# A transformer decoder layer: self-attention by products of its weights, another order of three engines' work, and key scaling moved from POOL to VectorE

## The edit

The weights of self-attention are multiplied ahead of the pipeline: G = Wq Wk^T and H = Wv Wo, by transposes and products on TensorE, kept side by side as `gh_w` in high and low halves. For each tile one projection to 512 columns gives U = xn G and W = xn H; the scores are U xn^T, for which ScalarE keeps a full copy of the transposed xn, and probabilities times W give the output, without a projection behind them. Copies and transposes follow this. TensorE's order puts the self-projection ahead of the first query transposes. The scaling of the keys moves from POOL to VectorE, there behind the first moments; the orders of VectorE and ScalarE are changed around it. The load of o_proj moves from ScalarE's queue to SyncE's.

```diff
--- before.py
+++ after.py
...
@@ -144,9 +144,13 @@
 
         wq_w = [sb(f"wq_w{n}", [P, C, QW], F32R) for n in (HI, LO)]
         wkv_w = [sb(f"wkv_w{n}", [P, C, 2 * KW], F32R) for n in (HI, LO)]
-        qkv_w = [sb(f"qkv_w{n}", [P, C, 3 * D], F32R) for n in (HI, LO)]
-        x_g, x_n, v = (sb(name, [P, D]) for name in ("x_g", "x_n", "v"))
-        qk = sb("qk", [P, 2 * D])
+        gh_w = [sb(f"gh_w{n}", [P, C, 2 * D], F32R) for n in (HI, LO)]
+        xn_t = sb("xn_t", [P, C, P])
+        ut = sb("ut", [P, C, P])
+        sb("projection_home_rest", [P, 2 * D])
+        x_g, x_n = (sb(name, [P, D]) for name in ("x_g", "x_n"))
+        sb("value_home", [P, D])
+        uw = sb("uw", [P, 2 * D])
         o_w = sb("o_w", [P, C, D])
         q_work = sb("q_work", [P, 2 * QW])
         bq_b = sb("bq_b", [P, QW])
...
@@ -275,8 +279,10 @@
         def flat(a):
             return a.rearrange("p a b -> p (a b)")
 
+        turned_weights = flat(k2[:, :, :]), flat(k2s[:, :, :]), v2_new[:, :]
+
         half = HEADS // 2
-        SMALL = 9
+        SMALL = 8
         LAG = 5
 
         FIRST = LAG + 1
...
@@ -420,6 +426,7 @@
             for part, source in ((gamma_b, gamma), (beta_b, beta)):
                 sp.dma_start(part[:, :], source.partition_broadcast(P)).then_inc(sig["norm_loaded"], 16)
             sp.dma_start(qkv_stage.rearrange("p (c n) -> p c n", c=C), split3(qkv)).then_inc(sig["qkv_loaded"], 16)
+            sp.dma_start(o_w[:, :, :], split3(o_proj)).then_inc(sig["o_loaded"], 16)
             kv_parts = kv_stage.rearrange("p (c n) -> p c n", c=C)
             sp.dma_start(kv_parts[:, :, 0:KW], split3(wk)).then_inc(sig["wkv_loaded"], 16)
             sp.dma_start(kv_parts[:, :, KW:2 * KW], split3(wv)).then_inc(sig["wkv_loaded"], 16)
@@ -534,11 +541,6 @@
                                         q2_rs[:, half:].unsqueeze(2).to_broadcast([P, half, HD]),
                                         ALU.mult).then_inc(sig["q_normed_b"], 1)
 
-            def scale_keys(t):
-                pool.wait_ge(sig["k_rstd"], t + 1)
-                nc.gpsimd.tensor_tensor(k2s[:, :, :], k2[:, :, :], k2_rs[:, :].unsqueeze(2).to_broadcast([P, KV, HD]),
-                                        ALU.mult).then_inc(sig["k_normed"], 1)
-
             def bias_values(t):
                 if isinstance(t, int) and t == 0:
                     pool.wait_ge(sig["small_loaded"], 16 * SMALL)
@@ -563,7 +565,6 @@
 
             def step(a, b, c, d, e, f):
                 at(d, power_keys)
-                at(d, scale_keys)
                 at(d, scale_queries)
                 at(a, power_x)
                 at(c, power_h1)
@@ -617,29 +618,24 @@
 
             def x_transpose(t):
                 pe.wait_ge(sig["x_normed"], t + 1)
-                pe.wait_ge(sig["qkt_copied"], t)
+                pe.wait_ge(sig["ut_copied"], t)
                 transpose_in(bank_a[:, 0, :], x_n).then_inc(sig["xn_transposed"], 1)
 
             def self_project(t):
                 if isinstance(t, int) and t == 0:
-                    pe.wait_ge(sig["qkv_lo"], 1)
+                    pe.wait_ge(sig["gh_lo"], 1)
                 pe.wait_ge(sig["xn_lo"], t + 1)
-                product(bank_a[:, 1, :], xnt, lambda b, c: qkv_w[b][:, c, 0:2 * D]).then_inc(sig["qk_projected"], 1)
-                product(bank_a[:, 0, 0:D], xnt, lambda b, c: qkv_w[b][:, c, 2 * D:3 * D])\
-                    .then_inc(sig["v_projected"], 1)
+                product(bank_a[:, 1, :], xnt, lambda b, c: gh_w[b][:, c, :]).then_inc(sig["uw_projected"], 1)
 
             def self_transpose(t):
-                pe.wait_ge(sig["qk_copied"], t + 1)
-                pe.wait_ge(sig["v_copied"], t + 1)
-                for c in range(2 * C):
-                    last = nc.tensor.transpose(bank_a[:, 0, c * P:(c + 1) * P], qk[:, c * P:(c + 1) * P],
-                                               identity[:, :])
-                last.then_inc(sig["qk_transposed"], 1)
+                pe.wait_ge(sig["uw_copied"], t + 1)
+                pe.wait_ge(sig["xn_kept"], t + 1)
+                transpose_in(bank_a[:, 0, :], uw).then_inc(sig["u_transposed"], 1)
 
             def self_score(t):
-                pe.wait_ge(sig["qkt_copied"], t + 1)
+                pe.wait_ge(sig["ut_copied"], t + 1)
                 for c in range(C):
-                    last = nc.tensor.matmul(bank_a[:, 1, 0:P], qkt[:, c, :], qkt[:, C + c, :], start=(c == 0),
+                    last = nc.tensor.matmul(bank_a[:, 1, 0:P], ut[:, c, :], xn_t[:, c, :], start=(c == 0),
                                             stop=(c == C - 1))
                 last.then_inc(sig["self_scored"], 1)
 
@@ -651,19 +647,8 @@
 
             def self_attend(t):
                 pe.wait_ge(sig["self_pt_copied"], t + 1)
-                for c in range(C):
-                    last = nc.tensor.matmul(bank_b[:, 0, c * P:(c + 1) * P], v[:, c * P:(c + 1) * P], p1t[:, :],
-                                            start=True, stop=True)
-                last.then_inc(sig["self_out"], 1)
-
-            def self_output(t):
-                if isinstance(t, int) and t == 0:
-                    pe.wait_ge(sig["small_loaded"], 16 * SMALL)
-                pe.wait_ge(sig["self_ot"], t + 1)
-                for c in range(C):
-                    last = nc.tensor.matmul(bank_b[:, 0, 0:D], o1t[:, c, :], o_w[:, c, :], start=(c == 0),
-                                            stop=(c == C - 1))
-                last.then_inc(sig["self_proj"], 1)
+                nc.tensor.matmul(bank_b[:, 0, 0:D], p1t[:, :], uw[:, D:2 * D], start=True, stop=True)\
+                    .then_inc(sig["self_proj"], 1)
 
             def x1_transpose(t):
                 pe.wait_ge(sig["x1_normed"], t + 1)
@@ -793,17 +778,16 @@
 
             def step(a, b, c, d, e, f):
                 at(c, self_attend)
+                at(b, self_project)
                 at(d, query_transpose, 0)
                 at_slot(f, x2_transpose)
-                at(b, self_project)
+                at(b, self_transpose)
                 at(f, route_score)
-                at(c, self_output)
-                at(b, self_transpose)
                 at(d, key_transpose)
                 at(d, query_transpose, 1)
                 at(b, self_score)
+                at(e, cross_attend, 1)
                 at(f, rank)
-                at(e, cross_attend, 1)
                 at(d, cross_score)
                 at(c, x1_transpose)
                 at(a, x_transpose)
@@ -818,7 +802,29 @@
                 at(c, value_project)
                 at(d, cross_attend, 0)
 
+            def weight_products():
+
+                parts = qkv_stage.rearrange("p (c n) -> p c n", c=C)
+                homes = bank_d[:, 0, :], bank_d[:, 1, :], bank_b[:, 0, :]
+                pe.wait_ge(sig["qkv_loaded"], 16)
+                for n, home in enumerate(homes):
+                    for j in range(C):
+                        for c in range(C):
+                            last = nc.tensor.transpose(home[:, j * D + c * P:j * D + (c + 1) * P],
+                                                       parts[:, c, n * D + j * P:n * D + (j + 1) * P], identity[:, :])
+                    last.then_inc(sig["w_turned"], 1)
+                turned = [part.rearrange("p (j d) -> p j d", j=C) for part in turned_weights]
+                pe.wait_ge(sig["w_copied"], 3)
+                pe.wait_ge(sig["o_loaded"], 16)
+                for c in range(C):
+                    for first, left, right in ((0, turned[0], turned[1]), (D, turned[2], o_w)):
+                        for j in range(C):
+                            last = nc.tensor.matmul(bank_c[:, c, first:first + D], left[:, j, c * P:(c + 1) * P],
+                                                    right[:, j, :], start=(j == 0), stop=(j == C - 1))
+                last.then_inc(sig["gh_made"], 1)
+
             pe.wait_ge(sig["identity_made"], 1)
+            weight_products()
             pipeline(pe, step)
 
         @block.scalar
@@ -847,24 +853,19 @@
                 last.then_inc(sig["k_sumsq"], 1)
 
             def x_high(t):
+                copy("xn_kept", flat(xn_t[:, :, :]), bank_a[:, 0, 0:D], "xn_transposed", t + 1)
                 copy("xn_hi", flat(xnt[HI][:, :, :]), bank_a[:, 0, 0:D], "xn_transposed", t + 1)
                 if isinstance(t, int) and t == 0:
                     copy("wkv_hi", flat(wkv_w[HI][:, :, :]), kv_stage, "wkv_loaded", 32)
 
-            def copy_qk(t):
-                copy("qk_copied", qk[:, :], bank_a[:, 1, :], "qk_projected", t + 1)
-
-            def copy_v(t):
-                copy("v_copied", v[:, :], bank_a[:, 0, 0:D], "v_projected", t + 1)
-
-            def copy_qkt(t):
-                copy("qkt_copied", flat(qkt[:, :, :]), bank_a[:, 0, :], "qk_transposed", t + 1)
+            def copy_uw(t):
+                copy("uw_copied", uw[:, :], bank_a[:, 1, :], "uw_projected", t + 1)
+
+            def copy_ut(t):
```

(49 more changed lines are left out.)

## The program it belongs to

```python
def _L0_attn_ref(x, qkv, o_proj, gamma, beta):
    x_norm = (x - mu) / jnp.sqrt(var + EPS) * gamma + beta
    q = x_norm @ qkv[:, :KEY]
    k = x_norm @ qkv[:, KEY:2 * KEY]
    v = x_norm @ qkv[:, 2 * KEY:]
    scale = 1.0 / jnp.sqrt(jnp.float32(KEY))
    scores = jnp.einsum('bsk,btk->bst', q, k) * scale
    scores = jnp.where(causal[None], scores, -jnp.inf)
    attn = jax.nn.softmax(scores, axis=-1)
    out = attn @ v
    out = out @ o_proj
    return out + residual
...
x = _layernorm(x + _L0_attn_ref(x, ...), axis=-1)
x = _layernorm(x + _L0_xattn_ref(x, ctx_2048, ...), axis=-1)
x = _layernorm(x + _L0_ffn_ref(x, ...), axis=-1)
```

## Where the time went without the edit

| | |
|---|---|
| median of 3 runs | 1585.93 us (1584.2 to 1597.05) |
| profiled execution: time, span | 1584.46 us, 1582.7 us |
| granted TensorE clock, whole span | 0.961 |
| busy over the span: TensorE, VectorE, ScalarE, POOL | 91%, 74%, 50%, 63% |
| busy from 440 to 780 us (340 us) | TensorE 335.35, VectorE 280.57, ScalarE 192.78, POOL 234.29 us |
| granted clock from 440 to 780 us | 0.99 |
| one step of the pipeline (two starts of the cross-attention output products, 501.04 and 529.70 us) | 28.66 us |
| first self-projection starts | 15.34 us |

### Profiler output for the unedited kernel

How to read it: one execution, slowest core, us unless ns; L and a number is a source line. 1 busy time by engine, 2 the same in 40 slices (tenths; PEclk the granted TensorE clock), 3 DMA queues, 4 the chain that set the end, 5 groups by cost and what they waited for, 6 DMA issues and landing times. The chain is left out here.

```text
span 1582.7 us, 35915 instructions
## 1 busy us (share of the span) xinstructions
PE 1444.7 (91%) x9744; PEld 1204.5 (76%) x9744; DVE 1164.3 (74%) x3731; ACT 798.4 (50%) x2678; POOL 1001.2 (63%) x991
## 2 busy tenths in 40 slices
PE   3799999999999999999999998289999999999585
PEld 2589889889898889888898886267776677776453
DVE  3668878878788778788788786446877778655486
ACT  3465565565655654655655643044444444444363
POOL 3447777677777657766776665437777777777321
PEclk8899999999999999999999997589999999999798
DMA  8342322323323212212122128678777787875896
GB/s 281 109 130 85 112 90 97 116 75 102 108 92 114 78 53 80 67 63 84 53 76 74 51 71 220 242 207 243 232 236 231 224 253 236 245 241 153 335 420 251
DMA packets 182741, 246.42 MB, mean 156 GB/s; under 512 B 30732, under 2 KB 159321, under 8 KB 178148
## 3 DMA queue, kind: packets, MB, share of 16 engines
q1 hardware_dynamic: 148948, 169.71, 34.3%
q0 software_dynamic: 27648, 69.28, 11.8%
q10 hardware_dynamic: 6032, 6.13, 1.1%
HBM read 136.19 MB, written 117.19 MB: 160 GB/s over the span
## 5 line engine op out<-in xcount | busy, mean ns | idle before, releaser
L1595 POOL DMA_INDIRECT expert_out_scratch<-y,target x320 | 317.9, 994 | 127.4 <-issue 70.4
L558 POOL DMA_INDIRECT slot_scratch<-xrow x256 | 274.0, 1070 | 189.5 <-DVE xrow L1206 66.9
L840 ACT ACTIVATE q_work<-q_work 128x128 f32<-128x128 f32 x512 | 151.1, 298 | 129.9 <-DVE q_work L1044 129.9
L1654 PE MATMUL bank_g<-gu,x_turned 128*128 (+1 forms) x1408 | 196.1, 283 | 7.5 <-issue 3.6
L1713 ACT ACTIVATE x_turned<-bank_x 128x512 f32<-128x512 f32 x176 | 105.1, 597 | 191.6 <-PE bank_x L1636 184.8
L765 PE MATMUL bank_d<-wo_w,o2t 128*128 128x256 f32 x1536 | 194.3, 287 | 2.0 <-DVE o2t L963 2.0
L765 PEld LDWEIGHTS bank_d<-wo_w,o2t 128*128 128x128 f32 x1536 | 188.5, 194 | 2.7 <-DVE o2t L963 2.7
L1654 PEld LDWEIGHTS bank_g<-gu,x_turned 128*128 128x128 f32 x1408 | 173.0, 193 | 22.4 <-issue 20.9
L507 POOL TENSOR_TENSOR q_rs<-q_ve,minus_half 128x8 f32<-128x8 f32 x64 | 105.7, 1651 | 86.4 <-DVE q_ve L1034 86.1
L1821 DVE COPY y<-bank_y 128x512 f32<-128x512 f32 x160 | 110.5, 691 | 55.9 <-DMA expert_out_scratch<-y,target 41.5
L613 PE MATMUL bank_c<-wq_w,x1t 128*128 128x512 f32 x576 | 144.7, 396 | 3.5 <-DVE x1t L963 3.2
(11 more groups left out here) (245 smaller groups left out, 3341.0 us busy)
## 6 DMA issues: line engine op xcount, KB each, us to landing
x_rows<-slot_scratch SPq DMA_DIRECT2D x320, 136.0 KB
results<-expert_out_scratch SPq DMA_DIRECT2D x32, 1024.0 KB, 8.8
slot_scratch<-zeros SPq DMA_DIRECT2D x16, 816.0 KB, 4.5
dp<-in_down SPq DMA_DIRECT2D x161, 64.0 KB, 9.0
slot_scratch<-zeros SPq DMA_DIRECT2D x8, 1088.0 KB, 9.5
gu<-in_gate_up SPq DMA_DIRECT2D x11, 768.0 KB, 8.9
expert_out_scratch<-y,target POOLq DMA_INDIRECT x320
token_row_scratch<-xrow SPq DMA_DIRECT2D x32, 136.0 KB, 1.7
```

The source lines that it names most:

```text
L558: nc.gpsimd.indirect_dma_start(out=slot_d[:, :], out_offset=bass.IndirectOffsetOnAxis(ap=xrow[slot][:, SLOT8 + k:SLOT8 + k + 1].bitcast(U3 ...
L840: last = nc.scalar.activation(q2s[:, h, :], q2[:, h, :], ACT.Square, accum_out=q2_ss[:, h:h + 1])
L1595: nc.gpsimd.indirect_dma_start(out=y_d[:, :], out_offset=bass.IndirectOffsetOnAxis(ap=target[n % 8][:, j:j + 1], axis=0), in_=y[s % 4][:, ...
L1654: mm = nc.tensor.matmul(bank_g[:, s % 2, j * P:(j + 1) * P], xt[s % 2][:, j, c, :], w, start=(c == 0), stop=(c == C - 1))
```

## A guess before measuring

TensorE was taken to bound the 32 attention tiles, with VectorE limiting the gain: 31 steps x 0.85 = 26 us less, 2 or 3 less at fill and drain, about 4.5 more at the start: 24 us net, 1561 us, range 1536 to 1577.

## On the chip

Slower: a run takes 5.4% more time than it did.

The kernel after takes 1677.27 us (median of 10 runs, 1667.12 to 1686.28), the kernel before in the same comparison 1592.3 us: ratio 1.0537, 95% interval 1.0503 to 1.0572. It is 5.4% slower; the forecast was 1561 us.

The account below looks back on a forecast made before the run.

Parts of the forecast that it names:

- 2.0 us of removed work: TensorE, each tile ahead of the key transposes: 2.4 us less busy time, counted as 2.0 us of schedule since matmuls overlap.
- 0.85 us would come back: Pipeline loop, each of 31 steps: closes about 0.85 us shorter, not 2.0, held by VectorE's scaled keys.
- 521.9: VectorE's key scaling: scaled keys ready at 521.9, where POOL had them at 520.95 and TensorE would come at 520.8.
- 521.19 and 0.6: VectorE ahead of the key transposes: first moments end at 521.19, then the key scaling takes 0.6 us.
- The forecast's own adverse case: VectorE's longer order delays x1's low halves and the router's choice: loop stays 28.7 us or grows 0.2, end 1590 us.
- 1.1 us of new idle time: TensorE in the loop: waits about 1.1 us a tile for VectorE.
- half of a 1024-column scaling: Key scaling moved to VectorE: takes half of 1.22 us, 0.6 us.
- 4.5 us were counted for the weight products: Start, ahead of the first projection: about 4.5 us more for sixteen 256-column passes, transposes and two rounds of copies.
- the forecast's price of 0.27 us each: Weight products at the start: sixteen 256-column passes at 23.0/84 = 0.27 us each.
- the expected gain: Whole kernel: 24 us net, to 1561 us; faster by over 1% given 0.77.

## Looking back

### Why the prediction was wrong

The forecast was 1561 us, 1.5% faster, with 1536 to 1577; the kernel became 5.4% slower, 1677.27 us.

**Main cause.** The new order of VectorE puts the router's choice, whose first instruction copies the router's logits out of PSUM, behind the key scaling and the h1 addition (self-attention's output added to x, with its moments). The key transposes reuse the PSUM bank that the logits stand in, so TensorE waits for that copy, 2.2 us idle in each step, and behind this gap, in 27 of 31 steps, its clock falls to 1.2 GHz (0.50), in a typical one for most of the next 4.6 us. Moving the router's choice ahead of the h1 addition, and nothing else, brought the kernel from 1677.3 to 1607.2 us. Filling the gap with 18 useless transposes, which leaves that wait where it is, brought it to 1623.1 us. So of the 81.1 us by which the 31 steps grew, 46.8 were the clock's, and the 34.3 that remained were the later key transposes (31 times 1.1 us).

**Right in kind: removed work comes back only in part.** The forecast held that the key transposes could come little earlier, because the work before them hangs on the previous transposes of the same loop, and that of 2.0 us of removed work 0.85 us would come back. With VectorE's order and POOL's key scaling as before, the key transposes came 9.6 us behind the previous probability transposes where it had been 10.3, 0.7 us. That this lies near 0.85 is luck: the 0.85 was worked out from scaled keys that VectorE makes, and here TensorE waited for the logits copy (0.41 us) and then for POOL's query scaling (0.33 us), so that a step became 28.5 us against 28.66, 0.2 us shorter.

**Wrong: what the key transposes wait for.** The forecast computed when the scaled keys are ready, 521.9 (its own terms, 521.19 and 0.6, add up to 521.8), and took this for the start of the transposes. The wait has two conditions. The second, that the logits have left the bank, was already close in the kernel before (VectorE's copy there ended at 521.82, the transposes started at 522.75, 0.9 us of slack), and the changed order puts the key scaling (1.1 us) and h1 with its moments (1.4 us) ahead of it. The forecast's own adverse case named the delayed router's choice, but priced it at 0.2 us a step; it cost 2.6 with the clock. Applied to the kernel before, with self-attention untouched, VectorE's new order and the key scaling on it took 1651.1 us against 1590.3: this half of the change alone makes 3.9%, with the clock at 0.99 from 440 to 780 us, so with almost no share of the clock.

**Wrong: no price for idle TensorE.** The forecast counted 1.1 us of new idle time in each step as free beyond its length. After 2.23 us of idle time, eight transposes took 1.63 us in place of 1.04, and the stretch from the key transposes to the cross scores 4.63 us at a clock of 0.63 in place of 2.97 at 1.00. The trace of the kernel before held the sign of it: behind the one step in which TensorE had to wait 4.65 us for the same copy, this stretch took 5.62 us at 0.51. The Trainium skill, "TensorE: Matmul & The Clock Gate", section "What's actually happening", says that a gate lets the array run at half or full rate by how busy it has been; the kernel with the filled gap agrees, 3.01 us at clock 1.00 behind the same wait.

**Wrong in size: the key scaling on VectorE.** Taken as half of a 1024-column scaling, 0.61 us; it took 1.09 us on average, and 1.98 when put first in the step. Its own duration was taken about right, 0.69 us in a step in which POOL's query scaling had ended 4.3 us earlier. In the usual step and when put first it ended about 0.55 us behind the end of POOL's query scaling, which runs at that time, as if VectorE stood still until POOL was done. POOL's next power took 1.00 us in place of 0.56 beside it. The Trainium skill, "SBUF — State Buffer", section "Who interferes with whom", says that a VectorE instruction with two SBUF inputs contends with a GpSimd instruction that reads SBUF, and that the port pair which the two share is an exclusive lock; these durations agree. The move thus frees POOL's queue of 1.0 us, but does not let the two scalings run side by side.

**Wrong in size: the start.** 4.5 us were counted for the weight products ahead of the first projection. The first self-projection starts 10.2 us later (25.51 against 15.34). The weights land 3.2 us later; ScalarE's own loads are now issued beside them, from 0.82 us on where it was 9.52, which is the likely reason and was not tested alone. The time from there to the projection grew by 7.0 us (12.8 against 5.8): the sixteen passes took 6.4 us where the forecast's price of 0.27 us each gives 4.3, and transposes and copies, for which it left 0.2 us, the rest. In the kernel with VectorE's old order the same passes took 3.6 us; why not here stays open. The first key transposes come 10.4 us later, and the part behind the last ones is 6.8 us shorter.

**Where the expected gain went.** Even with VectorE's order and POOL's key scaling as before, the rest of the change made the kernel 1.2% slower (1610.4 against 1590.3 us, 1.0078 to 1.0156); the weight products, the orders of TensorE and ScalarE and the moved load were not separated. The first 16 steps saved 4.5 us in all, since the second query transposes then wait for POOL, whose key and query scalings follow each other. The last 15 steps cost 19.5 us: the wait is about 0.8 us, and in the last seven of them the clock falls behind it (0.60 in one of them). The start costs 6.7 us, and the expert matmuls of the second phase, which the change does not touch, took 7.0 us longer in the profiled execution. Why a gap lowers the clock in some steps and not in others stays open: 1.42 us with the old self-attention did not (0.99 from 440 to 780 us); with the key scaling alone put back on POOL 1.34 us did in one step and 1.23 us in the next did not; and in the kernel after 2.24 to 2.32 us did not in three steps.

### What to carry to other kernels

Before an engine's order is changed, look in the trace before for a step in which the bound engine did have to wait, and at what the work behind that wait took. List all semaphores that the bound engine's next instruction waits on, and the slack of each, also of those that only free a shared PSUM bank: the one that ended last before is not the one that ends last afterwards. Work taken from the bounding engine in a loop comes back only up to the next wait, and an idle gap that takes its place can cost more than its length through TensorE's clock; filling the gap with useless work is a cheap test of that. The key scaling, a product of two SBUF operands moved from POOL to VectorE, did not run beside POOL's query scaling; price such a move from the end of POOL's instruction on, and not at its own duration alone.

### What the runs showed of the hardware

Adding 18 transposes per step to a TensorE that idled 2.2 us there made the kernel 54 us faster (1677.3 to 1623.1 us), since the granted clock behind the wait stayed at 1.00 in place of 0.63. Nearly equal gaps differ: in the kernel after, behind 2.2 to 2.3 us of idle time, the clock fell in most steps and held in three. VectorE's 512-column product of two SBUF operands lasted 1.12 us when issued 0.58 us before the end of POOL's scaling, and 1.98 us when issued 1.43 us before it, and ended 0.54 and 0.55 us behind that end; in a step in which that scaling had ended 4.3 us earlier it lasted 0.69 us.
